# A six-layer local attention block with a small attention beside it: per-sequence opening, attention in two of three turns, stored sequences at the end

## The diff under test

Three parts.

1. Opening. x is loaded as one sequence and then the other three. The weights, tables and constants are requested right behind it, the query and key weights in four slices with a semaphore each. The staging tiles xtok and xn0 get room of their own (in yT's first half). Sequence 0 is normalised on VectorE; the others' statistics and roots stand between VectorE's first rotations, and ScalarE normalises them and copies their transposes. TensorE runs seven small products on the identity ahead of the first transposes and again behind them. Turn -1 has lists of its own on all engines but SyncE, where VectorE does the first key tile's join and scale.
2. The small attention takes place in the 16 turns from 1 to 23 whose number isn't divisible by 3.
3. Ending. The three other sequences' transposes and their final sums stand behind the last sequence's joint product; its wide products use four banks, not five.

```diff
+ATTENTION_TURNS = [v for v in range(1, UNITS) if v % 3]
-        self.at = v - 1 if 1 <= v <= B * TILES else None
+        self.at = ATTENTION_TURNS.index(v) if v in ATTENTION_TURNS else None
...
-            sp.wait_ge(S["x_done"], B)
-            sp.dma_start(tabb[:, :, :, :], ftab).then_inc(S["tabb_loaded"], 16)
...
             def load_qk(l):
-                wait(sp, S["qk_full"], l * (B * TILES * 4))
-                sp.dma_start(wqk[:, :], wqks[l]).then_inc(S["wqk_loaded"], 16)
+                for n in range(4):
+                    if l:
+                        sp.wait_ge(S["qk_full"], l * (B * TILES * 4) - 3 + n)
+                    sp.dma_start(wqk[:, n * 512:(n + 1) * 512], wqks[l][:, n * 512:(n + 1) * 512]).then_inc(wqk_loaded[n], 16)
...
+            sp.dma_start(xtok[:, 0:TILES, :], tokens[:, 0:TILES, :]).then_inc(S["x_loaded"], 16)
+            sp.dma_start(consts[:, :], cst[:, C_ID:C_ID + P]).then_inc(S["ident_loaded"], 16)
+            sp.dma_start(xtok[:, TILES:B * TILES, :], tokens[:, TILES:B * TILES, :]).then_inc(S["x_rest"], 16)
             load_rotary(0)
+            sp.dma_start(tabb[:, :, :, :], ftab).then_inc(S["tabb_loaded"], 16)
             load_qk(0)
+            sp.dma_start(raw_rows[:, :], cst[:, P:C_END]).then_inc(S["const_loaded"], 16)
             load_joint(0)
+            load_small()
             load_ffn(0)
```

TensorE's list of turn -1:

```diff
+            def first(k):
+                pe.wait_ge(S["ident_loaded"], 16)
+                keep_busy(WARM_UP)
+                input_to_features(0)
+                keep_busy(WARM_UP)
+                proj(k, 4, 0, 4)
+                input_to_features(1)
+                proj(k, 5, 0, 1)
+                input_to_features(2)
+                proj(k, 5, 1, 3)
+                input_to_features(3)
+                to_features(k, 4, 0, 2)
```

ScalarE's, behind the first tile's first squares:

```diff
+                squares(k, 4, 1)
+                squares(k, 4, 2)
+                normalise_input(1)
+                squares(k, 4, 3)
+                normalise_input(2)
+                squares(k, 5, 0)
+                take_input(1)
+                normalise_input(3)
+                squares(k, 5, 1)
+                take_input(2)
+                casts()
+                take_input(3)
+                act.wait_ge(S["pool_ready"], 3)
+                features(k, 4, 0, 2)
```

VectorE's:

```diff
+            def first(k):
+                first_input()
+                other_stats()
+                rotate(k, 4, 0)
+                rotate(k, 4, 1)
+                squared_norms(k, 4, 0)
+                other_roots()
+                rotate(k, 4, 2)
+                rotate(k, 4, 3)
+                squared_norms(k, 4, 1)
+                first_keys_join()
+                norms(k, 4, 0, 8)
+                first_keys_scale()
+                rotate(k, 5, 0)
+                rotate(k, 5, 1)
+                rotate(k, 5, 2)
```

TensorE's list of the end:

```diff
-                for b in range(B - 1):
-                    end_batch(b)
-                end_joint(k, 1, 0, 16)
+                end_joint(k, 1, 0, 12)
                 end_tokens(0)
-                end_joint(k, 2, 0, 12)
+                end_joint(k, 1, 12, 16)
+                end_joint(k, 2, 0, 16)
                 end_normed(0)
-                end_joint(k, 2, 12, 16)
-                end_widen(k, 0, 0, 3)
+                end_batch(0)
+                end_batch(1)
                 end_tokens(1)
-                end_widen(k, 0, 3, 6)
+                end_widen(k, 0, 0, 6)
+                end_narrow(0)
+                end_batch(2)
                 end_normed(1)
-                end_narrow(0)
+                end_output(0)
                 end_widen(k, 1, 0, 6)
-                end_output(0)
                 end_narrow(1)
                 end_output(1)
```

More of the change, by code:

```diff
@@ L54 @@
 MOVES = 10
+WARM_UP = 7
 JOINT_PARTS = ((0, 2), (2, 3), (3, 4))
@@ L111, in program, with sbuf @@
     with ctx:
-        def sbuf(name, shape, dt=F32, where=ctx):
-            return where.enter_context(nc.sbuf_tensor(name, shape, dt))
+        def sbuf(name, shape, dt=F32):
+            return ctx.enter_context(nc.sbuf_tensor(name, shape, dt))
         def sem(name):
@@ L248, in scores_read, with run_turns @@
             eng.wait_ge(S["sc_used"], min(n, UNITS * TILES))
-        def run_turns(turn, last):
-            for v in range(-1, UNITS):
+        def run_turns(first, turn, last):
+            first(Turn(-1))
+            for v in range(0, UNITS):
                 turn(Turn(v))
@@ L348, in _, with keep_busy, input_to_features @@
             mm, tr = nc.tensor.matmul, nc.tensor.transpose
-            pe.wait_ge(S["const_loaded"], 32)
-            for b in range(B):
+            def keep_busy(n):
+                for i in range(n):
+                    mm(ps[:, 5, 0:P], ident, ident, start=True, stop=True)
+            def input_to_features(b):
                 pe.wait_ge(S["xn0_ready"], b + 1)
+                wait(pe, S["x_done"], b - 1)
                 for t in range(TILES):
-                    last = tr(ps[:, b, t * P:(t + 1) * P], xn0[:, b * TILES + t, :], ident)
+                    last = tr(ps[:, 6 + b % 2, t * P:(t + 1) * P], xn0[:, b * TILES + t, :], ident)
                 last.then_inc(S["pro_full"], 1)
-            pe.wait_ge(S["x_done"], B)
-            pe.wait_ge(S["a_loaded"], 7 * 16)
             def latent(k):
@@ L361, in latent @@
                     return
-                pe.wait_ge(S["xcur_ready"], k.v)
+                pe.wait_ge(S["xcur_ready"], k.at + 1)
+                if k.v == 1:
+                    pe.wait_ge(S["a_loaded"], 7 * 16)
                 scores_read(pe, k.count(0))
@@ L400, in proj @@
                 for n in range(n0, n1):
+                    if t == 0 and b == 0:
+                        pe.wait_ge(wqk_loaded[n], l * 16 + 16)
                     wait(pe, S["prod_ready"], g * 4 + n - 2)
@@ L420, in to_features @@
                     if i % 2 == 0:
-                        pe.wait_ge(S["rot_ready"], k.count(off) * 2 + i // 2 + 1)
+                        pe.wait_ge(S["rot_ready"], max(2, k.count(off) * 2 + i // 2 + 1))
                     bank, full = ring_take(k, ("t", off, i))
@@ L435, in local_scores @@
                     wait(pe, S["sc_used"], k.count(off))
+                    if v == 0 and t == 0:
+                        pe.wait_ge(S["casts"], 1)
+                        pe.wait_ge(S["pool_ready"], 3)
+                        pe.wait_ge(S["x_done"], B)
                     if t == 0 and k.at is not None:
-                        pe.wait_ge(S["a_bias"], v)
+                        pe.wait_ge(S["a_bias"], k.at + 1)
                     if t == 2 and k.at is not None:
-                        pe.wait_ge(S["ot_ready"], v)
+                        pe.wait_ge(S["ot_ready"], k.at + 1)
                     if t == 3 and k.at is not None:
-                        pe.wait_ge(S["acc_done"], v)
+                        pe.wait_ge(S["acc_done"], k.at + 1)
                     if t == 1 and k.unit(-1):
@@ L665, in end_batch @@
                 pe.wait_ge(S["sum_ready"], 1)
-                pe.wait_ge(S["sc_used"], UNITS * TILES)
-                end_transpose((6, 7, 2)[b], lambda t: xT[:, b * T + t * P:b * T + (t + 1) * P], (0, TILES), "fin_full")
+                if b == 0:
+                    pe.wait_ge(S["sc_used"], UNITS * TILES)
+                elif b == 1:
+                    pe.wait_ge(S["end_x1"], 3)
+                else:
+                    pe.wait_ge(S["y_ready"], 1)
+                end_transpose((7, 2, 7)[b], lambda t: xT[:, b * T + t * P:b * T + (t + 1) * P], (0, TILES), "fin_full")
             def end_tokens(i):
@@ L719, in last @@
                 weigh_tokens(k, -1, 2, 4)
-                for b in range(B - 1):
-                    end_batch(b)
-                end_joint(k, 1, 0, 16)
+                end_joint(k, 1, 0, 12)
                 end_tokens(0)
-                end_joint(k, 2, 0, 12)
+                end_joint(k, 1, 12, 16)
+                end_joint(k, 2, 0, 16)
                 end_normed(0)
-                end_joint(k, 2, 12, 16)
-                end_widen(k, 0, 0, 3)
+                end_batch(0)
+                end_batch(1)
                 end_tokens(1)
-                end_widen(k, 0, 3, 6)
+                end_widen(k, 0, 0, 6)
+                end_narrow(0)
+                end_batch(2)
                 end_normed(1)
-                end_narrow(0)
+                end_output(0)
                 end_widen(k, 1, 0, 6)
-                end_output(0)
                 end_narrow(1)
                 end_output(1)
-            run_turns(turn, last)
+            run_turns(first, turn, last)
         @block.scalar
@@ L761, in heads_to_features, with casts, normalise_input, take_input @@
                 if k.at is not None:
-                    act.wait_ge(S["ot_full"], k.v)
+                    act.wait_ge(S["ot_full"], k.at + 1)
                     fn(oT[:, :], ps[:, 6, 0:P], ACT.Copy).then_inc(S["ot_ready"], 1)
-            act.wait_ge(S["pool_ready"], 3)
+            def casts():
```

(70 more changed lines are left out.)

120 lines of the change are left out of this document (50 added, 70 removed).

## The program it belongs to

```python
xn = _layernorm(x, axis=-1)
# branch 1: attention across the 16 heads of one token (8 wide each), k and v from a 32-wide latent
q = apply_rope(xn @ Wq + bq); k, v = split((xn @ Wdown + bdown) @ Wup + bup); k = apply_rope(k)
att = softmax(einsum('bthd,btgd->bthg', q, k) / sqrt(8))
branch1 = einsum('bthg,btgd->bthd', att, v) @ Wout + bout
# branch 2: six layers, 16 heads of 64, windows of 32 tokens and the window before
for i in range(6):
    y = attn_layer(shift_tokens(y), Wqkv[i], q_scale[i], k_scale[i], Wo[i]) + y   # l2norm, rotary with scale
    y = ffn_layer(shift_tokens(y), ln_g[i], ln_b[i], W1[i], b1[i], W2[i], b2[i]) + y
out = x + branch1 + branch2
```

## Baseline

| what | before |
|---|---|
| median of three runs | 1704.7 us |
| profiled execution, its own time | 1703.27 us |
| its span | 1701.5 us |
| TensorE busy | 1616.2 us (95%) |
| VectorE busy | 1504.9 us (88%) |
| GpSimd / ScalarE busy | 1155.3 us (68%) / 1051.0 us (62%) |
| 601 to 875 us, four turns with attention: TensorE / VectorE busy | 266.64 / 256.57 of 274 us |
| 1153 to 1422 us, one such turn in four: TensorE / VectorE busy | 265.40 / 231.90 of 269 us |
| granted TensorE clock in these two stretches | 1.00 / 1.00 |

### One profiled run, no edit

How to read it: one execution, slowest core, us unless ns; L and a number is a source line. 1 busy time by engine, 2 the same in 40 slices (tenths; PEclk the granted TensorE clock), 3 DMA queues, 4 the chain that set the end, 5 groups by cost and what they waited for, 6 DMA issues and landing times.

```text
span 1701.5 us, 46108 instructions
## 1 busy us (share of the span) xinstructions
PE 1616.2 (95%) x19026; PEld 949.8 (56%) x19026; DVE 1504.9 (88%) x3035; ACT 1051.0 (62%) x1824; POOL 1155.3 (68%) x544
## 2 busy tenths in 40 slices
PE   2789999999999999999999999999999999999998
PEld 1555555565555555555555555555565555555556
DVE  5799999999999999999988999999897887987864
ACT  1556676585666665756657566566585676666653
POOL 1677867766778767777786777876664775756650
PEclk8899999999999999999999999999999999999999
DMA  4200102111001021010111100102101101101020
GB/s 121 50 18 10 25 2 53 26 40 26 17 10 50 5 50 38 2 25 14 41 26 40 26 17 10 50 5 50 38 2 26 25 27 25 29 12 25 2 50 26
DMA packets 74528, 48.33 MB, mean 28 GB/s; under 512 B 5936, under 2 KB 71632, under 8 KB 73552
## 3 DMA queue, kind: packets, MB, share of 16 engines
q1 hardware_dynamic: 74320, 45.38, 10.9%
HBM read 19.93 MB, written 1.05 MB: 12 GB/s over the span
## 4 chain that ended last, share of the span: by engine, by line
PE 75%; DVE 14%; POOL 4%; issue 4%; ACT 1%; DMA 1%; POOLq 0%; SPq 0%; DVEq 0%
PE banks L502 17%; PE banks L402 16%; PE banks L487 9%; PE banks L425 8%; PE banks L554 7%; PE banks L455 6%; PE banks L471 4%; PE banks L566 3%; DVE ss L1163 2%; DVE sm L1199 2%; DVE negm L1189 2%; POOL rot L1487 2%; POOL rot L1497 1%; DVE ms L1156 1%; DVE prob_sum L1209 1%
## 5 line engine op out<-in xcount | busy, mean ns | idle before, releaser
L1497 POOL TENSOR_TENSOR rot<-rot,ny 128x1024 f32<-128x1024 f32 x192 | 365.3, 1904 | 313.8 <-DVE ny L1019 307.0
L1487 POOL TENSOR_TENSOR rot<-rot,ms 128x1024 f32<-128x1024 f32 x192 | 453.9, 2366 | 15.0 <-DVE ms L1156 15.0
L402 PE MATMUL banks<-wqk,xsa 128*128 128x512 f32 x768 | 402.0, 616 | 16.9 <-DMA wqk<-in_wqks 14.8
L502 PE MATMUL banks<-yT,mh 128*128 128x512 f32 x736 | 331.8, 593 | 0.0
L834 ACT ACTIVATE yT<-banks 128x512 f32<-128x512 f32 x384 | 215.1, 594 | 149.5 <-PE banks L487 147.9
L789 ACT ACTIVATE sq<-banks 128x512 f32<-128x512 f32 x384 | 226.3, 597 | 128.2 <-PE banks L402 126.2
L1154 DVE TENSOR_TENSOR rot<-banks,tab 128x512 f32<-128x512 f32 x384 | 259.2, 675 | 27.7 <-ACT sq L789 27.2
L1507 POOL TENSOR_TENSOR pn<-sm,rinv 128x1024 f32<-128x1024 f32 x96 | 184.2, 1918 | 128.5 <-DVE rinv L1216 123.0
L1156 DVE TENSOR_TENSOR ms<-banks,tab 128x512 f32<-128x512 f32 x384 | 261.3, 680 | 0.3 <-POOL rot L1487 0.2
L425 PEld LDWEIGHTS banks<-consts,rot 128*128 128x128 f32 x1536 | 181.7, 143 | 131.0 <-issue 84.4
L1163 DVE TENSOR_REDUCE ss<-sq 128x16 f32<-128x1024 f32 x192 | 231.5, 1209 | 18.0 <-ACT sq L789 18.0
(11 more groups left out here) (132 smaller groups left out, 2007.5 us busy)
## 6 DMA issues: line engine op xcount, KB each, us to landing
x_win<-x_tok SPq DMA_DIRECT2D x144, 128.0 KB, 2.6
wqk<-in_wqks SPq DMA_DIRECT2D x6, 1024.0 KB, 5.1
wv_s<-in_wvt SPq DMA_DIRECT2D x6, 512.0 KB, 4.5
wo_s<-in_wo SPq DMA_DIRECT2D x6, 512.0 KB, 5.8
x_win<-x_tok SPq DMA_DIRECT2D x48, 64.0 KB, 2.1
x_win<-x_tok SPq DMA_DIRECT2D x48, 48.0 KB, 2.1
w_s<-in_w SPq DMA_DIRECT2D x6, 341.0 KB, 3.1
w_s<-in_w SPq DMA_DIRECT2D x6, 192.0 KB, 3.1
```

Source lines behind the costliest of these rows:

```text
L402: mm(ps[:, (g * 4 + n) % 3, :], xsa[:, c:c + P], wqk[:, n * 512:(n + 1) * 512], start=True, stop=True).then_inc(S["qk_full"], 1)
L502: last = mm(ps[:, 7, :], mh[:, e, p, :], yT[:, e, p, :], start=(n == 0), stop=(n == 2 * PAIRS - 1))
L1487: g.tensor_tensor(rot[:, off % 2, heads, :], rot[:, off % 2, heads, :], ms[:, heads, :], ALU.add).then_inc(S["join_done"], 1)
L1497: g.tensor_tensor(rot[:, off % 2, heads, :], rot[:, off % 2, heads, :], ny[:, off % 2, heads].unsqueeze(2).to_broadcast([P, H, E]), ALU.mu ...
```

## Forecast, written ahead of the run

It took TensorE (95% busy) to bound the steady part, VectorE next at 88%, and loads and VectorE the opening. Sum: 1704.7 - 16 (opening) - 3 (attention) - 3 (ending) = 1683 us, range 1670 to 1694 at 8 in 10.

## Timing with the edit

Faster: a run takes 1.0% less time than it did.

| what | before | after |
|---|---|---|
| median | 1704.29 us (4 runs, 1700.53 to 1706.19) | 1686.44 us (4 runs, 1683.52 to 1690.02) |
| ratio | | 0.9899, 95% interval 0.9868 to 0.9929 |
| profiled execution, its own time / span | 1703.27 / 1701.5 us | 1690.02 / 1688.2 us |
| TensorE / VectorE busy | 1616.2 / 1504.9 us | 1620.4 / 1504.3 us |

The profiled execution of after is the longest of its four (1690.02, 1689.27, 1683.52 and 1683.61 us), so its span shows only 13.3 us of the gain.

A forecast was written before the change was run, and what follows sets the result against it.

The forecast's parts named there:

- the opening: Before turn 0: products start some 19 us earlier, about 3 us go back in added work; net -16 us.
- the attention: Attention turns: five attentions move to late turns, and some VectorE lateness is worked off between; net -3 us.
- the ending: End: twelve transposes leave the last joint product's path, second half's normalisation starts earlier, about 2 us return; net -3 us.
- the first query products start 19 us earlier: Opening: first weight slice lands near 13 us, where the first query product started at 32.29 us before.
- about 3 us go back: Opening: roots, one join and one scale enter VectorE's first turn; ScalarE gets some 8 us of normalising and copying.
- VectorE's lateness is worked off in the turns between: Attention turns: turns without attention let VectorE catch up some; part of the net -3 us.
- the last turns have room: Late turns: moved attentions pay the same 2.5 us, except in the last one or two, where little other work is left.
- The second half's normalisation: Ending: it was to start some 4 us earlier, part of the net -3 us.
- The second half's transposes: Ending: they now stand behind the first half's narrow product, which takes about 2 us back.
- The strongest way to the other side: All sixteen attention turns stall TensorE 2 us more each, ScalarE's work eats the opening's gain: about 1715 us; slower 0.02.

## Review

### Why the prediction was right in its sum, and wrong in one of its three terms

The prediction took 16 us off for the opening, 3 for the attention and 3 for the ending: 1683 us, with a range of 1670 to 1694. 1686.44 us was measured, within the range. The opening is the main cause of the gain. The three terms fared differently.

**The opening (predicted -16 us): right, and the main cause of the measured gain.** With the new opening alone, the attention and the ending put back as before, the kernel took 1686.42 us where the one before took 1704.68 us beside it (ratio 0.9899), the same ratio as with the whole change. The prediction said that the first query products start 19 us earlier and that about 3 us go back in VectorE's and ScalarE's added work. They started 20.6 us earlier (32.29 to 11.70 us), and turn 0's first token move (SyncE's first copy of a turn) came 16.05 us earlier (53.04 to 36.99 us), so 4.5 us went back. In three other traces with the same opening 3.1 us went back. The difference is the clock: the four products just ahead of the move (31.34 us after) took 3.47 us after at a granted clock of 0.52, and 1.88 us in these three at 1.00.

Of the two ideas in the opening, the per-sequence order carries more. With the loads held back until the first sequence was copied, turn 0's first move came 11.1 us earlier than before; these loads still went out at 9.89 instead of 22.79 us, which the order alone made possible. With the loads at once, but all sixteen tiles normalised first, it came 3.2 us earlier. Both together gave 16.05 us in the trace of after, and 15.6 to 18.0 us in the four others with the same opening. The sum of the two alone, 14.3 us, is less than that. What the small products on the identity bring was not isolated.

**The attention (predicted -3 us): the sign is right, the size is not settled.** The reasons given were that VectorE's lateness is worked off in the turns between, and that the last turns have room. The stretch from turn 1's to turn 23's first token move took 1493.3 to 1496.2 us in three traces with the attention in turns 1 to 16, and 1488.0 to 1493.5 us in five with it spread, 5 us less between the medians. TensorE's busy time hardly changed (1464.0 and 1463.1 us in two kernels that differ in nothing else). Its idle time fell from 29.3 to 25.8 us there, and from 29.3 to 32.6 us in the three traces to 24.2 to 27.9 us in the five. So the gain is waits of TensorE. Between those two kernels' times the gain was 3 us (1686.42 and 1683.37 us); with the new ending in both it was 4 us (1690.45 and 1686.44 us). In each pair the intervals overlap.

The stages show where it comes from, by the same eight traces:

| stage | attention in turns 1 to 16 | attention spread |
|---|---|---|
| turns 1 to 16 (16 and 11 attention tiles) | 1097.3 to 1101.7 us | 1082.4 to 1087.3 us |
| turns 17 to 22 (none and 4) | 394.4 to 396.7 us | 404.7 to 406.2 us |
| turn 23's move to the ending's mark (none and 1) | 54.2 to 54.7 us | 54.5 to 55.0 us |

In the two kernels that differ in nothing else, five tiles fewer save 14.6 us, 2.9 each, and four tiles cost 10.2 us, 2.6 each. The fifth, in turn 23, costs nothing (54.7 and 54.5 us). That is the room in the last turn that the prediction named. The marks cut it only roughly, as a part of turn 23's attention runs ahead of its first token move. Which waits shrink in turns 1 to 16 was not isolated. The trace of after happened to show 1493.5 us for the whole stretch, so before and after alone would have said that this part does nothing.

**The ending (predicted -3 us): wrong in sign.** From the mark (the start of the joint product's second stretch of 256 columns) to the end, five traces with the new ending took 34.4 to 34.9 us, three with the old one 32.2, 32.2 and 33.9. With the old ending put back and nothing else changed the kernel took 1683.37 us, where it took 1686.44 with the new one. Three steps failed:

- The second half's normalisation was to start some 4 us earlier. Its statistics started 18.2 us behind the mark instead of 19.0, so 0.8 us earlier. The joint product did end earlier (VectorE's sum of it started at 14.1 instead of 16.7 us). The gain was then used up on the way to the statistics, 4.1 instead of 2.3 us: ScalarE copies the transposed tokens behind two gates, and the second of them waits until 1671.14 us for its part of the wide product, which in the new list stands behind these tokens' transposes. The old list had three of its six parts ahead of them.
- The second half's transposes were to stand behind the narrow product, and that was to take about 2 us back. They did start 2.9 us later (25.3 instead of 22.35 us behind the mark), but this was the wrong cause. With them moved ahead of the first half's sixth wide part and its narrow product, and nothing else changed, they started at 21.5 us, and the stage still took 34.4 us.
- What the prediction left out is the idle time of TensorE while VectorE does the second half's statistics. The old list did all six parts of the first half's wide product and all twelve transposes of the stored sequences ahead of it. The new one leaves the sixth part (with four banks instead of five it needs one that VectorE frees later) and four transposes for behind it. TensorE restarted at nearly the same point (21.5 to 22.35 us behind the mark), and from there to the end took 9.8 us before, 12.6 us after.

Part of this is the clock. With the old ending and the attention spread, the same 2.7 us of idle time were followed by a granted clock of 0.72 over 6 us, where the kernel before had 1.00, and restart to end took 11.5 instead of 9.8 us. The 6 us behind the idle time show 0.72 after, too. So about 1.7 of the 2.8 us are clock, and about 1.0 is the added work (an estimate from these two traces). Where the clock fell with either ending, the old one took 33.9 us and the new ones 34.4 to 34.9, so 0.5 to 1.0 us of loss is left. TensorE's idle time in the new ending was 3.3 to 3.7 us, and the clock fell in all five traces; in the old it was 2.7 us, and the clock fell in one of three. These eight traces suggest that the longer idle time makes it fall more often; they don't show it. How much of the added work comes from the four banks and how much from the changed order stays open: no run gave the new ending its fifth bank back.

That the sum came out so near is in part luck. For the attention and the ending together the prediction took 6 us off, and their shares nearly cancel: -3 to -5 for the attention, +2 to +4 for the ending and the turn ahead of it. The opening brought more than predicted where the clock held, 17.5 to 18.0 us.

The strongest way to the other side, 1715 us by stalls in the moved attention turns and ScalarE's extra work, didn't appear: the stage of turn 23, which now has an attention tile, grew by 0.7 us, and turn 0 by 0.2 us.

### What to carry to other kernels

In an opening, find the smallest piece of the input that lets the bottleneck engine start, and do the rest in the gaps of the engines that wait. Requests alone, ahead of a long serial preparation, brought 3.2 of the 16 us here. In an ending, don't ask only what ends earlier, but what TensorE has left to do while it waits for a chain on VectorE. Work that stood ahead of that wait and is moved behind it is paid in full, here in part at half clock. Where work can be moved, move it to a stage that has room: the attention tile in the last turn cost nothing that the traces show, those in the turns before it 2.6 us each. A pair of traces can't show a part of 3 to 5 us in a stage of 1490 us that varies as much from one trace to the next; a stage table over every kernel that shares the part can.

### What the runs showed of the hardware

**The granted clock after the same idle time isn't always the same.** Idle times of TensorE of 2.70 to 2.71 us at the same place of the same list ended twice with the clock at full speed, once with 0.72 over the next 6 us. In the opening the same four products took 1.88 us at a granted clock of 1.00 in three traces, and 3.47 and 3.20 us at 0.52 and 0.56 in two, and the time from the first query product to turn 0's first token move was 23.9 us in the three and 25.3 us in the two. The Trainium skill, page "TensorE: Matmul & The Clock Gate", section "What's actually happening", says that only two levels exist, 1.2 and 2.4 GHz; stretches of 2 us in these traces showed 0.50 and 1.00, and values between only where a change could fall inside the stretch, which agrees.

**A tiny VectorE operation can last until a GpSimd one ends.** The timeline of the opening after:

```profile
5.09 0.17 DVE L1081 TENSOR_SCALAR nt<-prod 128x4 int32<-128x4 int32 x1
...
16.13 2.34 POOL L1609 TENSOR_TENSOR rot<-rot,ms 128x1024 f32<-128x1024 f32 x1 [2.35 <-DVE ms L1259]
...
17.09 1.41 DVE L1081 TENSOR_SCALAR nt<-prod 128x12 int32<-128x12 int32 x1
...
18.54 0.17 DVE L1083 SCALAR_TENSOR_TENSOR nt<-nt 128x12 f32<-128x12 f32 x1
```

Twelve elements per partition took 1.41 us and ended at 18.50 us, just behind GpSimd's join (18.47), which had started first. The same operation on four elements took 0.17 us at 5.09 us, with GpSimd idle. Five other traces show 1.40 or 1.41 us at this place, each ending 0.02 to 0.03 us behind GpSimd's join. The Trainium skill, page "SBUF — State Buffer", section "Who interferes with whom", says that VectorE and GpSimd share a port pair as an exclusive lock held for the whole instruction, and that tensor_scalar can be among those that take it. The trace agrees. It put 1.2 us into VectorE's first turn, a part of the 3.1 to 4.5 us that went back.
